# Two stacked graph-attention layers: row 32p + n instead of 128n + p on partition p of tile n

### What is the reference?

```python
def L0(item_embs, entity_embs, adj, W, a):        # alpha 0.2
    Wh, We = item_embs @ W, entity_embs @ W
    scores = (Wh @ a1)[:, None] + (We @ a2)[None, :]
    e = where(scores > 0, scores, 0.2 * scores)
    e = where(adj > 0, e, NEG_BIG)
    return elu(softmax(e, axis=1) @ entity_embs + item_embs)

def L1(x, adj, W, a, bias):                       # alpha 0.01
    wh = x @ W
    e = leaky_relu((wh @ a_src)[:, None] + (wh @ a_dst)[None, :], 0.01)
    return softmax(where(adj > 0, e, NEG_INF), axis=1) @ wh + bias

x = layernorm(x + L0(x, E, adj, W0, a0))
x = layernorm(x + L1(x, adj, W1, a1, bias))
```

### Which lines change?

Row 32p + n of E, x, adj and out now lies on partition p of tile n. Of E and x each partition reads one run of 8 KB, where it read 32 runs of 256 bytes; of out it writes 1 or 2 KB in one run; adj is read in runs of 8 KB before and after. The columns of the mask keep their order in memory, so the 128 columns of a column tile are now every 32nd byte of `v`: the stationary operand is read with that step. In `row_max`, outside the first chunk of layer 1 the mask is read in order and `u_row` in steps of 128 elements (256 bytes); in that chunk `u_row` is read in order and the mask in steps of 32 bytes. The first chunk of layer 0 waits for all of `u_row` ahead of its first piece.

```diff
--- before.py
+++ after.py
@@ -68,6 +68,11 @@
 
         v = sb("v", [P, JT, N], FP8)
         v_bytes = v[:, :, :].bitcast(I8)
+
+
+        adj_tiles = adj.rearrange("(p n) j -> p n j", p=P)
+        v_cols = v[:, :, :].rearrange("p t (c n) -> p t n c", n=JT)
+        v_col_bytes = v_bytes.rearrange("p t (c n) -> p t n c", n=JT)
         adj_in = sb("adj_in", [P, AB, HALF], I32)
         u_row = sb("u_row", [P, N], BF16)
         S_row = sb("S_row", [P, 2, CW])
@@ -293,7 +298,7 @@
             def load_half(H):
                 if H >= AB:
                     wait_v(sp, H - AB)
-                sp.dma_start(adj_in[:, H % AB, :], adj[H // 2 * P:(H // 2 + 1) * P, H % 2 * HALF:(H % 2 + 1) * HALF])\
+                sp.dma_start(adj_in[:, H % AB, :], adj_tiles[:, H // 2, H % 2 * HALF:(H % 2 + 1) * HALF])\
                     .then_inc(adj_landed[H % AB], 16)
 
             def load_S(C):
@@ -317,13 +322,13 @@
 
             def store_out(C):
                 sp.wait_ge(new_done, C + 1)
-                sp.dma_start(out[rows(C), :].rearrange("(r p) f -> p r f", p=P), tB[:, 0:R(C), :])\
+                sp.dma_start(out.rearrange("(p n) f -> p n f", p=P)[:, xcols(C), :], tB[:, 0:R(C), :])\
                     .then_inc(out_written, 16)
 
             sp.dma_start(wraw[:, 0, :], W0).then_inc(w_loaded, 16)
             for k in range(2):
                 sp.dma_start(acol[:, k:k + 1], a0[k * F:(k + 1) * F, :]).then_inc(w_loaded, 16)
-            sp.dma_start(VE[:, :, :], E.rearrange("(n p) f -> p n f", p=P)).then_inc(e_loaded, 16)
+            sp.dma_start(VE[:, :, :], E.rearrange("(p n) f -> p n f", p=P)).then_inc(e_loaded, 16)
             for H in range(AHEAD):
                 load_half(H)
             for C in range(NCH):
@@ -480,7 +485,7 @@
             act.dma_start(wraw[:, 1, :], W1).then_inc(w_loaded, 16)
             for k in range(2):
                 act.dma_start(acol[:, 2 + k:3 + k], a1[k * F:(k + 1) * F, :]).then_inc(w_loaded, 16)
-            act.dma_start(X[:, :, 0:F], x.rearrange("(n p) f -> p n f", p=P)).then_inc(x_loaded, 16)
+            act.dma_start(X[:, :, 0:F], x.rearrange("(p n) f -> p n f", p=P)).then_inc(x_loaded, 16)
             act.wait_ge(memsets, 1)
             act.dma_start(W1d[:, :], W1).then_inc(W1d_loaded, 16)
             for half in range(2):
@@ -680,11 +685,10 @@
 
                 at = pieces_before(C) + n
                 rt = chunks[C][1] + r
-                cols = slice(q * QW, (q + 1) * QW)
                 if layer(C) == 0:
                     wait_v(dve, 2 * rt + q // 2)
                 if C == 0:
-                    dve.wait_ge(u_saved, (q + 1) * QW // (GT * P))
+                    dve.wait_ge(u_saved, JT // GT)
                 if C == NC:
                     cols = early(q)
                     for c in u_of(q):
@@ -692,10 +696,16 @@
                             dve.wait_ge(u_landed[c], 16)
                         else:
                             dve.wait_ge(u_saved, JT // GT + 1)
+                    mask = v_col_bytes[:, rt, cols.start // P:cols.stop // P, :]
+                    u, w = u_row[:, cols].rearrange("p (n c) -> p n c", c=P), cols.stop - cols.start
+                    unused = junk[:, at % 2, 0:w].rearrange("p (n c) -> p n c", c=P)
+                else:
+                    mask = v_bytes[:, rt, q * QW:(q + 1) * QW].rearrange("p (c n) -> p c n", n=JT)
+                    u = u_row[:, :].rearrange("p (n c) -> p c n", c=P)[:, q * P // Q:(q + 1) * P // Q, :]
+                    unused = junk[:, at % 2, 0:QW].rearrange("p (c n) -> p c n", n=JT)
                 if at >= 2:
                     dve.wait_ge(max_done, at - 1)
-                d.tensor_tensor_reduce(out=junk[:, at % 2, 0:cols.stop - cols.start],
-                                       in0=v_bytes[:, rt, cols], in1=u_row[:, cols], scale=1.0, scalar=-3.0e38,
+                d.tensor_tensor_reduce(out=unused, in0=mask, in1=u, scale=1.0, scalar=-3.0e38,
                                        op0=ALU.mult, op1=ALU.max, accum_out=um[:, r, q:q + 1]).then_inc(max_done, 1)
 
             def diagonals(C):
@@ -919,7 +929,7 @@
                         wait_buf(pe, "step", k)
                     for r in range(R(C)):
                         last = t.matmul(zps[:, buf("step", k), r * P:(r + 1) * P],
-                                        v[:, chunks[C][1] + r, J * P:(J + 1) * P], D[:, C % 2, r, :],
+                                        v_cols[:, chunks[C][1] + r, J, :], D[:, C % 2, r, :],
                                         start=(r * P % BANK == 0 and not seeded(k)), stop=True,
                                         skip_group_check=True)
                     last.then_inc(turned, 1)
```

### What does the profiler show before the change?

One profiled execution on the slowest core, in us unless ns is written; L12 is line 12 of the kernel. 1 busy time (PEld: TensorE's weight loads), 2 busy tenths in 40 slices (PEclk: granted clock), 3 DMA queues, 4 the chain that ended last, 5 costly groups with the idle time before them and its releaser, 6 DMA issues.

```text
span 685.1 us, 14470 instructions
## 1 busy us (share of the span) xinstructions
PE 519.2 (76%) x6004; PEld 228.4 (33%) x6005; DVE 590.1 (86%) x965; ACT 518.5 (76%) x593; POOL 168.5 (25%) x146
## 2 busy tenths in 40 slices
PE   1204778996989769898997704878888988899894
PEld 1002344442434324443454402323333333333341
DVE  1999999999889997888646979999999999798685
ACT  0665997897899968786865604997997989688773
POOL 3020000363007530174048000001310440141150
PEclk9999988898999989999999955999999999999997
DMA  8889785777665754440200000000001000000000
GB/s 183 316 292 330 285 287 208 246 246 247 216 205 190 283 175 165 133 147 32 70 2 2 17 31 1 1 31 3 1 9 32 1 16 1 17 1 17 1 17 9
DMA packets 18633, 76.48 MB, mean 112 GB/s; under 512 B 6552, under 2 KB 8776, under 8 KB 10376
## 3 DMA queue, kind: packets, MB, share of 16 engines
q1 hardware_dynamic: 16520, 73.58, 30.9%
q10 hardware_dynamic: 1792, 1.18, 0.8%
q0 software_dynamic: 256, 0.80, 0.5%
HBM read 74.47 MB, written 1.09 MB: 110 GB/s over the span
## 4 chain that ended last, share of the span: by engine, by line
DVE 28%; PE 14%; issue 4%; ACT 4%; POOL 3%; POOLq 0%; DVEq 0%; ACTq 0%
DVE junk L697 15%; PE acc L882 8%; DVE zps L780 7%; PE zps L921 5%; ACT Pm L601 3%; PE acc L889 1%; DVE D L719 1%; DVE tAB L672 1%; POOL tAB L411 0%; DVE tot L730 0%; DVE tot L734 0%; PE zps L856 0%; POOL rstd L443 0%; POOL tAB L390 0%; POOL tAB L410 0%
## 5 line engine op out<-in xcount | busy, mean ns | idle before, releaser
L601 ACT ACTIVATE Pm<-zps,ebias 128x1024 f32<-128x1024 f32 (+1 forms) x320 | 293.7, 935 | 108.2 <-DVE zps L780 81.5
L697 DVE CUSTOM_DVE_ANT_0 junk<-v,u_row 128x1024 int8<-128x1024 int8 (+2 forms) x256 | 321.6, 1296 | 0.1
L921 PE MATMUL zps<-D,v 128*128 128x128 bf16 x2048 | 175.2, 225 | 52.6 <-DVE D L719 34.6
L780 DVE SCALAR_TENSOR_TENSOR zps<-S_row,tau_col,zps 128x1024 f32<-128x1024 f32 (+1 forms) x136 | 142.1, 1050 | 57.8 <-PE zps L921 55.4
L921 PEld LDWEIGHTS zps<-D,v 128*128 128x128 fp8e4 x2048 | 120.2, 100 | 214.5 <-issue 90.9
L593 ACT ACTIVATE zps<-S_row,ntau_col 128x1024 f32<-128x1024 f32 (+1 forms) x184 | 176.6, 960 | 5.2
L882 PE MATMUL acc<-Pm,VE 128*32 128x512 f32 (+1 forms) x1280 | 151.3, 546 | 16.1 <-ACT tAB L536 8.4
L882 PE MATMUL acc<-Pm,X 128*32 128x512 f32 (+1 forms) x1280 | 145.3, 526 | 22.6 <-ACT Pm L601 16.3
L374 POOL TENSOR_TENSOR tAB<-flag,totW 128x520 f32<-128x520 f32 (+1 forms) x8 | 8.4, 1056 | 329.8 <-issue 194.7
L889 PE MATMUL acc<-Pm,ones 128*32 128x256 f32 (+1 forms) x1280 | 89.4, 353 | 0.0
L889 PEld LDWEIGHTS acc<-Pm,ones 128*32 128x32 f32 x1280 | 43.6, 116 | 74.4 <-issue 64.8
(11 more groups left out here) (138 smaller groups left out, 262.0 us busy)
## 6 DMA issues: line engine op xcount, KB each, us to landing
adj_in<-in_adj SPq DMA_DIRECT2D x64, 1024.0 KB, 5.0
S_row<-S_rows_scratch SPq DMA_DIRECT2D x5, 512.0 KB, 4.0
S_row<-S_rows_scratch SPq DMA_DIRECT2D x3, 256.0 KB, 3.3
u_row<-u_row_scratch SPq DMA_DIRECT2D x3, 256.0 KB, 4.1
out<-tAB SPq DMA_DIRECT2D x3, 256.0 KB, 2.6
S_row<-S_rows_scratch POOLq DMA_DIRECT2D x1, 512.0 KB, 10.6
S_row<-S_rows_scratch POOLq DMA_DIRECT2D x1, 256.0 KB, 5.6
out<-tAB SPq DMA_DIRECT2D x2, 128.0 KB, 2.0
```

What stands on the lines that cost most here:

```text
L601: a.activation(Pm[:, k % PB, 0:R(C) * P], zps[:, buf("step", k), 0:R(C) * P], ACT.Exp, bias=ebias[:, int(seeded(k)), J:J + 1])\
L697: d.tensor_tensor_reduce(out=junk[:, at % 2, 0:cols.stop - cols.start], in0=v_bytes[:, rt, cols], in1=u_row[:, cols], scale=1.0, scalar=-3 ...
L780: d.scalar_tensor_tensor(z, S_row[:, C % 2, 0:R(C) * P], tau_col[:, J:J + 1], z, ALU.max, ALU.add).then_inc(z_done, 1)
L921: last = t.matmul(zps[:, buf("step", k), r * P:(r + 1) * P], v[:, chunks[C][1] + r, J * P:(J + 1) * P], D[:, C % 2, r, :], start=(r * P % ...
```

### How fast was the old version?

| | |
|---|---|
| time, median of 3 runs | 686.48 us |
| the profiled execution | 687.3 us, span 685.1 us |
| TensorE (PE) busy | 519.2 us, 76% |
| VectorE (DVE) busy | 590.1 us, 86% |
| ScalarE (ACT) busy | 518.5 us, 76% |
| GpSimd (POOL) busy | 168.5 us, 25% |
| row_max (L697), 256 pieces | 321.6 us of DVE, mean 1296 ns |
| DMA, packets under 512 B | 6552 of 18633 |
| mean granted TensorE clock | 0.942 |

### Did it help?

The edit cost 26.5% of the run time.

The changed kernel takes 870.96 us (median of 10 runs) where the kernel before takes 688.13 us beside it. The ratio is 1.2654, with a 95% interval of 1.2616 to 1.2692: 183 us slower.

The account below looks back on a forecast made before the run. VectorE was taken to bound most of the kernel, row_max being over half its work. The terms 10 + 55 + 55 + 5 - 6 = 119 us gave 805 us, with a range of 745 to 855 us.

Parts of the forecast that it names:

- the price of a piece: In row_max, reading u_row with a step costs 0.63 ns per element, 0.64 us per piece of 1024.
- the idle time that was to absorb part of it: In each layer, 10 to 25 us of VectorE's added 72 us fit its idle time, leaving +50 to 60 us.
- the start: At the kernel's start, E and x land 5 to 7 us earlier, less about 0.5 us waiting for u_row.
- the pieces between the layers: Row_max pieces between layer 0 and layer 1 add about 5 us.
- VectorE bounds the kernel in both layers: VectorE is busy for 115.0 of 130 us inside layer 0 and 143.5 of 150 us inside layer 1.
- The rival that such a stream would hide the step: In row_max, a 2-byte stream beside an in-order one-byte stream hides the step: 680 us; chance of faster 0.15.
- The 16 pieces ahead of the first step: At the start, the 16 row_max pieces before the first step are all exposed: +10 us.
- All that follows E and x moves up with them: After the loads at the start, all later work begins earlier as E and x land some 5 to 7 us earlier.
- The stationary loads cost nothing: On TensorE, loads with a step of 32 bytes may cost something, but it has slack: nothing added.

Follow-up runs that it names:

- u_in_order: The changed kernel with u_row alone put back in the order of the mask's bytes, stationary loads still stepped: 727.42 us, 1.0549 times the kernel before.
- u_step_alone: The kernel before with only the step of 256 bytes in u_row added, rows and stationary loads as before: 865.6 us, 1.2556 times the kernel before.

### Why was the prediction wrong?

The direction and the cause were right, and the size was not: 805 us was forecast, with a range up to 855 us, and 871 us was measured. The main cause of the loss is the step of 256 bytes with which VectorE reads `u_row` in row_max. In the kernel before that step alone gave 865.6 us, and without it the changed kernel took 727.4 us; by either, once ScalarE's slow writes in these two kernels are taken off, it stands for about 159 us of the 183. The rest are a later start (7 us), the 16 pieces between the layers, which read the mask with a step (12 us), and the stationary loads (a few us).

The forecast added 119 us and the profiled span grew by 184. Of the 65 us that were missing, the price of a piece made 24, the idle time that was to absorb part of it 19, the start 13, the pieces between the layers 7, and smaller things 2.

- *VectorE bounds the kernel in both layers.* Right. Its busy time rose by 190.2 us and the span by 184.1 us, and in windows inside the layers it is now busy for 128.0 of 130 us and 147.3 of 150 us.
- *A wide step costs 0.64 us for each piece of 1024 elements, by a column sum that took 3.58 us where one in order took 2.29.* Right for a piece by itself, and this is still the term that failed most. At the start 1.22 us became 1.86 to 1.91 us, and this in a two-byte stream beside a one-byte one. The rival that such a stream would hide the step, at 680 us, is thereby wrong. But 240 pieces went from a mean of 1.296 to 2.040 us, 0.744 us each, which makes 24 us more than the sum had. Sorted by what ran beside them in the two traces, pieces beside neither TensorE nor GpSimd went from 1.22 to 1.88 us, those beside TensorE but not GpSimd from 1.22 to 1.98 us, and those that GpSimd's work touched from 1.49 to 2.22 us. Beside TensorE a piece in order took no longer, and a piece with a step 0.1 us longer; what does it was not taken apart. The price of a piece alone is thus too low for one in the stream of work.
- *10 to 25 us of it would go into VectorE's idle time in each layer.* Right in layer 0, where 15.3 us of 95.9 were absorbed; wrong in layer 1, where 84.9 us were added, the span rose by 85.6 us and nothing was absorbed. VectorE's idle time there was 31.2 us and stayed 31.9. Of the 31.2 us, 14.8 lay in the last chunk, which has no row_max piece beside it, and of the other 16.4 us 15.6 were left, at the passage between the layers and at the first steps of a chunk, where VectorE has written the diagonals and waits for TensorE. The window of layer 1 before the change had shown 6.5 us idle in 150.
- *The 16 pieces ahead of the first step cost 10 us.* Right: the busy time of row_max in that stage rose from 18.65 to 29.34 us.
- *The pieces between the layers add about 5 us.* They added 12 us: the eight of 1152 elements went from 1.50 to 2.31 us, the four of 1280 from 1.49 to 2.47 us and the four of 512 from 0.69 to 1.06 us.
- *Runs of 8 KB give back 6 us at the start.* Wrong in sign: the start ended 7.2 us later. E's product began at 9.67 us instead of 16.10, but x's began at 18.09 instead of 13.38 us. In the kernel before the first 8 KB packet of adj moved at 14.3 us, behind E; now adj followed E at about 8.3 us and shared the DMA engines with x. With adj held back until x had landed x's product began at 13.62 us and the kernel took 866.5 us in one run. Between 9 and 16 us the queue of adj moved 192 packets, 176 of them of 8 KB, and that of x 191 of 4 KB, so that adj took two thirds of the bytes (1.44 of 2.22 MB).
- *All that follows E and x moves up with them.* In the trace before, the all-reduce followed VectorE's sums at once: the sum over x's product stood behind the one over E's on VectorE (22.04 us), so an earlier E looked like a gain. In the three kernels with the new order of the rows these sums were through 5.0 to 6.4 us before the all-reduce, which still ran only 8.3 to 9.6 us after GpSimd's product with x had ended. The profile calls that gap "issue" and names nothing that it waited for; its cause stays open. So E, landed early, gained nothing.
- *The stationary loads cost nothing, as TensorE has slack.* Nearly right. They grew from a mean of 100 to 152 ns, 43 us of busy time. With the order of `u_row` alone put back, layer 0 is 12.4 us longer than before (351.75 for 339.31 us), of which the 12 pieces in it that read the mask in steps of 32 bytes take 10.8 (2.36 us for 1.50 in the eight of 1152 elements, 2.47 for 1.49 in the four of 1280). The last stage is 9.3 us longer, with 1.9 us of waiting for a copy and 1.5 us of the four small pieces in it. So the stationary loads cost 2 us in the one and at most 6 us in the other; ScalarE's copies may have a part in the latter. In the changed kernel itself the last chunk, which has neither copies nor row_max pieces, shows their price bare, 46.03 us for 44.41 (before first; length, then busy us of PE, PEld, DVE, ACT, POOL, granted clock, DMA share, GB/s):

```profile
640.69:685.10 44.41, 32.93 (x412) 14.07 (x412) 29.64 (x47) 23.72 (x38) 12.31 (x13) 0.91 0.04 10
```

```profile
823.17:869.20 46.03, 34.95 (x412) 17.42 (x412) 29.70 (x48) 23.77 (x38) 12.36 (x13) 0.93 0.03 10
```

### What carries over to other kernels?

A layout that makes DMA pieces long can be paid for on every later read: here 2 MB of input landed in longer runs once, and 240 passes of the engine that sets the time read with a wide step. Price a step on the engine's own operation in the trace, and leave room for its neighbours: the price taken from an operation that ran alone was 0.1 us in 0.74 too low. Take idle time off such a sum only where the profile shows it between the very instructions that grow. At the start of a kernel, ask of a load that ends sooner what will take its place on the DMA engines, and whether the next input is still in flight then.

### What did the runs show of the hardware?

- In row_max VectorE read a stream with a step of 2, 4 or 8 bytes as fast as in order (1.23 us for 1024 elements) and with one of 16, 32, 64 or 256 bytes in 1.87 to 2.00 us. The mask, of one-byte elements, had steps of 2, 8, 16 and 32 bytes, and `u_row`, of two-byte elements, steps of 4, 8, 16, 32, 64 and 256 bytes. Both streams with a wide step took 2.03 us.
- ScalarE lost far more when it wrote with a step. The eight evictions of 512 elements into `u_row` took 17.95 us with a step of 64 bytes (`u_in_order`) and 18.37 us with one of 256 bytes (`u_step_alone`), where they took 4.74 us in order. The copy of 2048 bf16 elements with a step of 64 bytes in its output took 9.2 to 9.5 us, with 256 bytes 9.3 to 9.7 us, some 4.6 ns per element.
- TensorE loaded eight one-byte 128x128 stationaries in a row, with a step of 32 bytes, in 0.58 us where it took 0.45 us in order. In stretches in which TensorE was busy throughout (4.65 of 4.65 us from 619.09 us on before, 4.94 of 4.94 us from 798.53 us on after) at a granted clock of 1.00, a step with eight such loads came every 1.65 us where it came every 1.55 us. Two steps that follow each other, before and then after:

```profile
620.64 0.45 PEld L921 LDWEIGHTS zps<-D,v 128*128 128x128 fp8e4 x8 [0.84 <-issue]
...
622.19 0.45 PEld L921 LDWEIGHTS zps<-D,v 128*128 128x128 fp8e4 x8 [0.84 <-ACT Pm L601]
```

```profile
800.17 0.59 PEld L931 LDWEIGHTS zps<-D,v 128*128 128x128 fp8e4 x8 [0.84 <-issue]
...
801.82 0.58 PEld L931 LDWEIGHTS zps<-D,v 128*128 128x128 fp8e4 x8 [0.84 <-ACT Pm L606]
```

- Two DMA queues that both had work from 9 to 16 us moved like numbers of packets, 192 (176 of them of 8 KB) and 191 (all of 4 KB), and so 1.44 and 0.78 MB.
